# Relu attention by batches with one accumulator bank and preparations between its units; GpSimd's shifted copy in another order

## What was changed

Stage A goes batch by batch (eight heads of a batch, then the next), with one accumulator bank; the first product of a batch opens it and the last closes it, and VectorE takes the sum when the next batch begins. The values get a bank of their own. The stage starts when batch 0 is normalised and turned and the first half of the head products is there; the other batches' transposes, the router's logits, the transposes for stage B, the weight products and the first two projections of stage B stand behind units given by number. The descent runs two steps a unit in units 5 to 14, the choice in units 15 to 28. The loops over heads are written out, so that weights are read where they lie, without GpSimd's copy. Some loads are issued by ScalarE's queue. The W2C products behind the stage run in pairs on two banks. GpSimd's shifted copy takes all partitions first and the upper half is then written over, with a semaphore in place of two drains.

```diff
-        bv, o = part(stage, o, [PAIRS, D])
-        aq, o = part(stage, o, [HA, D])
-        ak, o = part(stage, o, [HA, D])
-        RT, o = part(stage, o, [B, RT_ROWS])
+        w2c_space = W2C[:].rearrange("p a b -> p (a b)")
+        bv, o = part(w2c_space, o, [PAIRS, D])
+        aq, o = part(w2c_space, o, [HA, D])
+        ak, o = part(w2c_space, o, [HA, D])
+        RT, o = part(w2c_space, o, [B, RT_ROWS])
...
-        J_GA, J_XNT, J_WV, J_XLNT, J_END = 0, 2, 6, 8, 12
-
-        STEP_HEADS = NITER // UNITS
+        NUA = B * HA
+        J_GA, J_XNT, J_WV, J_XLNT, J_END = (0, 2), (1, 3, 4, 5), (6, 7), (8, 9, 10, 11), 12
+        AT_XNT, AT_LOGITS, AT_WV, AT_XLNT, AT_G2, AT_NULL, AT_B = (None, 1, 2, 2), 3, 4, (5, 5, 6, 6), 8, 12, (28, 30)
+        DESCEND_FROM, STEPS_A_UNIT, CHOOSE_FROM = 5, 2, 15
...
-                pool.tensor_copy(vS[0:W, u % 2], vB[0:W, u % 2])
-                pool.drain()
-                pool.tensor_copy(vS[W:P, u % 2, 1:BLK], vB[W:P, u % 2, 0:BLK - 1]).then_inc(vS_in, 1)
-                pool.drain()
+                pool.tensor_copy(vS[:, u % 2, 1:BLK], vB[:, u % 2, 0:BLK - 1]).then_inc(vS_in, 1)
+                pool.wait_ge(vS_in, 2 * u + 1)
+                pool.tensor_copy(vS[0:W, u % 2], vB[0:W, u % 2]).then_inc(vS_in, 1)
...
-            def clear_sums(b):
-
-                pe.matmul(bank(b), identb[:], zerob[:], start=True, stop=False)
...
+            def a_y(k):
+                b, h = divmod(k, HA)
+                at_least(pe, y_in, k)
+                pe.wait_ge(prep_in, max(J_GA[h // 4], J_XNT[b]) + 1)
+                pe.matmul(bank(7), GA[:, h, :], xnT[:, b, :], start=True, stop=True).then_inc(y_out, 1)
+
+            def a_v(k):
+                b, h = divmod(k, HA)
+                at_least(pe, v_in, k)
+                if k == 0:
+                    pe.wait_ge(s_wv, 16)
+                for i in range(BLK):
...
+                    t = pe.matmul(ps[:, 3, q0:q1], vN[:, k % 2, m, :], simA[:, k % 2, s, at:at + q1 - q0],
+                                  start=(h == 0 and s == 0 and m == 0), stop=(h == HA - 1 and s == 2), skip_group_check=True)
+                if h == HA - 1 and s == 2:
+                    t.then_inc(pv_done, 1)
...
-            def close(b):
-
-                pe.matmul(bank(b), identb[:], zerob[:], start=False, stop=True).then_inc(pv_done, 1)
...
+            score_products(0)
+            pe.wait_ge(s_ident, 16)
+            turn_tokens(0, xn, s_xn, J_XNT[0])
+            a_y(0)
+            a_v(0)
+            for k in range(NUA):
+                a_scores(k, 0)
+                if k > 0:
+                    a_sums(k - 1, 2)
+                if k + 1 < NUA:
+                    a_y(k + 1)
+                a_scores(k, 1)
+                a_sums(k, 0)
+                if k + 1 < NUA:
+                    a_v(k + 1)
+                a_scores(k, 2)
+                a_sums(k, 1)
+                if k == 0:
+                    score_products(1)
+                for b in range(1, B):
+                    if k == AT_XNT[b]:
+                        turn_tokens(b, xn, s_xn, J_XNT[b])
+                if k == AT_LOGITS:
+                    route()
+                if k == AT_WV:
+                    turn_values(0)
+                    turn_values(1)
+                for b in range(B):
+                    if k == AT_XLNT[b]:
+                        turn_tokens(b, xh2, s_xh2, J_XLNT[b])
+                if AT_G2 <= k < AT_NULL:
+                    if k == AT_G2:
+                        pe.wait_ge(s_wc, 32)
+                        pe.wait_ge(prep_in, J_END)
+                    weight_pair(2 * (k - AT_G2), 0, cq, ck, (0, 1))
+                if k == AT_NULL:
+                    null_weights()
+                if k == AT_B[0]:
+                    pe.wait_ge(s_wq, 1)
+                    pe.wait_ge(w_in, W_NULL + 1)
+                if k in AT_B:
+                    b_project(AT_B.index(k))
+            a_sums(NUA - 1, 2)
...
-            def late_weights(n):
-
-                for j in (n, n + 1):
-                    pe.wait_ge(w_in, W_W2C + max(j - 1, W2C_IN_A))
-                    product(bank(6 + j % 2), j, cv, co).then_inc(w_out, 1)
-
-            pe.wait_ge(v_in, UNITS * HA)
             b_values(0)
+            pe.wait_ge(v_in, NUA)
+            pe.wait_ge(y_in, NUA)
+            pe.wait_ge(relu_in, 2 * NUA)
+            weight_pair(0, W_W2C, cv, co, (6, 7))
+            weight_pair(2, W_W2C, cv, co, (6, 7))
+            b_project(2)
             code_columns()
-            late_weights(0)
-            late_weights(2)
-            b_project(2)
-            late_weights(4)
-            late_weights(6)
+            weight_pair(4, W_W2C, cv, co, (6, 7))
...
+            heads = slice(0, HA // 2)
+            act.dma_start(aq[:, heads, :], dram["Wq"][heads].rearrange("h e d -> e h d")).then_inc(s_wa[0], 16)
+            act.dma_start(ak[:, heads, :], dram["Wk"][heads].rearrange("h e d -> e h d")).then_inc(s_wa[0], 16)
+            act.dma_start(wvT, dram["WvT"]).then_inc(s_wv, 16)
+            act.dma_start(causal[:], dram["causal"]).then_inc(s_causal, 16)
...
+                if DESCEND_FROM <= k < CHOOSE_FROM:
+                    descend(2 * (k - DESCEND_FROM), first=(k == DESCEND_FROM))
+                a_relu(k, 1)
+                if DESCEND_FROM <= k < CHOOSE_FROM:
+                    descend(2 * (k - DESCEND_FROM) + 1)
...
+            moments(0)
+            spread_of(0, BLK)
+            moments(1)
+            dve.wait_ge(s_ln, 1)
+            rsqrt_step(0, slice(0, BLK))
+            normalize(0)
+            moments(2)
+            moments(3)
+            spread_of(BLK, NB)
+            a_v(0)
+            dve.wait_ge(s_ln, 2)
+            rsqrt_step(0, slice(BLK, NB))
+            chosen_so_far = 0
+            for k in range(NUA):
+                a_diag(k)
+                b, h = divmod(k, HA)
+                if h == 0 and b > 0:
+                    sums(b - 1)
+                if k + 1 < B:
+                    normalize(k + 1)
+                if DESCEND_FROM <= k < CHOOSE_FROM:
+                    if k == DESCEND_FROM:
+                        dve.wait_ge(s_spread, 16 * WQ)
+                        dve.tensor_reduce(rsmax[:], RS[:], AX.X, ALU.max)
+                        dve.drain().then_inc(r_start, 1)
+                    else:
+                        descend(2 * (k - DESCEND_FROM))
+                    descend(2 * (k - DESCEND_FROM) + 1)
...
+                if k == 1:
+                    second_spreads()
+                    clear_logits()
+                if k == 2:
+                    dve.wait_ge(s_ln, 3)
+                    rsqrt_step(slice(1, 3), slice(0, NB))
+                if k == 3:
+                    second_normalize(0)
+                    second_normalize(1)
+                    take_logits()
+                if k == 4:
+                    second_normalize(2)
+                    second_normalize(3)
+                    rms_normalize(0)
+                if k == 5:
+                    rms_normalize(1)
+                if k == 6:
+                    rms_normalize(2)
+                if k == 7:
+                    rms_normalize(3)
+                if k == 13:
+                    swap_windows()
+                if k in (AT_B[0] + 1, AT_B[1] + 1):
+                    if k == AT_B[0] + 1:
+                        dve.wait_ge(w_in, W_NULL + 1)
+                    b_rope((k - AT_B[0]) // 2)
+
+
+            sums(B - 1)
```

More of the change, by code:

```diff
@@ L313, in build @@
         s_rtw = sem("s_rtw")
-        s_zero = sem("s_zero")
+        s_causal = sem("s_causal")
+        s_identb = sem("s_identb")
         s_wb = sem("s_wb")
@@ L622, in _ @@
             t.then_inc(s_wq, 1)
-            with pool.Fori(2, HA) as h:
-                head(h)
             def add(s):
                 k, qk = s % 2, s % 2
-                pool.wait_ge(sT_in, 2 if s == 0 else B)
+                pool.wait_ge(sT_in, B if s % 2 else B // 2)
                 pool.wait_ge(roped, 2 * (s + 1))
@@ L754, in job, with score_products @@
             def job(k):
[L755 to L767, removed]
+                at_least(pe, prep_in, k - 1)
+                return bank(k % 2)
+            def score_products(j):
                 pe.wait_ge(s_wa[j], 32)
-                to = job(J_GA + j)
+                to = job(J_GA[j])
                 for k in range(4):
@@ L773, in _, with turn_tokens, turn_values @@
                 t.then_inc(prep_out, 1)
[L774 to L777, removed]
+            def turn_tokens(b, tokens, turned, at):
+                to = job(at)
+                pe.wait_ge(turned, b + 1)
                 for k in range(BLK):
-                    t = pe.transpose(to[:, k * P:(k + 1) * P], xn[:, b * BLK + k, :], ident[:])
+                    t = pe.transpose(to[:, k * P:(k + 1) * P], tokens[:, b * BLK + k, :], ident[:])
                 t.then_inc(prep_out, 1)
[L781 to L788, removed]
+            def turn_values(j):
```

(263 more changed lines are left out.)

203 lines of the change are left out of this document (51 added, 152 removed).

## The program it belongs to

```python
xn = layernorm(x)
# branch 1: attention of 8 heads with relu in place of softmax
scores = einsum('bhne,bhme->bhnm', xn @ Wq, xn @ Wk)
sim = where(causal, relu(scores), 0) / n
s = xn + einsum('bhnm,bhmv->bnv', sim, xn @ Wv)
# branch 2: local attention in windows of 64 (16 heads), a router (20 steps of
# coordinate descent, then top-k), and attention among the routed tokens
g = silu(ffn(xn))
out = x + s * g
```

## Where the time went without the edit

| | before |
|---|---|
| median of 3 runs | 720.38 us (719.35 to 721.27) |
| the profiled execution's own time | 722.49 us |
| its span in the profile | 720.7 us |
| PE busy | 679.5 us (94%) |
| DVE busy | 483.0 us (67%) |
| ACT busy | 406.1 us (56%) |
| POOL busy | 261.6 us (36%) |
| chain that ended last, PE's share | 80% |

### Profiler output for the unedited kernel

One profiled execution on the slowest core, in us unless ns is written; L12 is line 12 of the kernel. 1 busy time (PEld: TensorE's weight loads), 2 busy tenths in 40 slices (PEclk: granted clock), 3 DMA queues, 4 the chain that ended last, 5 costly groups with the idle time before them and its releaser, 6 DMA issues.

```text
span 720.7 us, 16732 instructions
## 1 busy us (share of the span) xinstructions
PE 679.5 (94%) x5786; PEld 550.1 (76%) x5792; DVE 483.0 (67%) x1105; ACT 406.1 (56%) x1488; POOL 261.6 (36%) x382
## 2 busy tenths in 40 slices
PE   4899999999999989999999999899899999999795
PEld 3687888887887757787877877788688788788674
DVE  6533333338988678887787878547778777877672
ACT  3354444442221457777677677758666666756761
POOL 2130000000000479776777767214545344333110
PEclk9999999999999989999999999999899999999999
DMA  8802000000000232333333333212656555545432
GB/s 254 323 1 65 1 0 0 0 0 0 0 0 1 60 89 61 99 81 88 80 96 85 87 90 93 54 38 89 192 169 195 156 167 169 164 138 168 132 110 66
DMA packets 66619, 65.98 MB, mean 92 GB/s; under 512 B 12369, under 2 KB 52401, under 8 KB 65905
## 3 DMA queue, kind: packets, MB, share of 16 engines
q1 hardware_dynamic: 60320, 45.90, 23.2%
q0 software_dynamic: 6224, 19.14, 7.5%
HBM read 29.50 MB, written 18.61 MB: 67 GB/s over the span
## 4 chain that ended last, share of the span: by engine, by line
PE 80%; DVE 8%; ACT 4%; issue 3%; POOL 1%; DVEq 1%; SPq 1%; DMA 1%; ACTq 0%; POOLq 0%
PE ps L833 10%; PE ps L845 9%; PE ps L1160 7%; PE ps L894 7%; PE ps L1135 5%; PE ps L1094 5%; PE ps L1144 5%; PE ps L1017 4%; PE ps L820 4%; PE ps L814 4%; PE ps L965 4%; PE ps L1003 3%; PE ps L991 3%; PE ps L1030 3%; ACT stage L1388 2%
## 5 line engine op out<-in xcount | busy, mean ns | idle before, releaser
L1388 ACT ACTIVATE stage<-ps,nmB 128x128 f32<-128x128 f32 x256 | 91.6, 387 | 49.5 <-DVE nmB L1779 49.5
L1456 ACT ACTIVATE early<-ps,nmC 128x128 f32<-128x128 f32 (+1 forms) x224 | 77.7, 360 | 57.6 <-DVE nmC L1854 56.6
L641 POOL TENSOR_TENSOR early<-stage 128x512 f32<-128x512 f32 x64 | 88.6, 1406 | 54.5 <-DVE stage L1747 44.5
L845 PE MATMUL ps<-stage 128*128 128x128 f32 (+2 forms) x448 | 86.1, 321 | 1.4 <-DVE stage L1640 1.2
L833 PE MATMUL ps<-stage,early 128*128 128x128 f32 (+2 forms) x448 | 87.1, 323 | 0.0
L833 PEld LDWEIGHTS ps<-stage,early 128*128 128x128 f32 x448 | 66.0, 194 | 24.5 <-issue 15.5
L845 PEld LDWEIGHTS ps<-stage 128*128 128x128 f32 x448 | 65.5, 191 | 12.1 <-issue 1.9
L1635 DVE COPY stage<-ps 128x512 f32<-128x512 f32 x32 | 22.1, 692 | 70.6 <-PE ps L820 70.2
L1333 ACT ACTIVATE stage<-ps 128x512 f32<-128x512 f32 x64 | 31.4, 491 | 65.2 <-PE ps L833 65.2
L603 POOL COPY gscr<-early 128x128 f32 (+1 forms) x8 | 2.4, 294 | 167.9 <-PE ps L814 167.9
L894 PE MATMUL ps<-early 128*128 128x512 f32 x128 | 62.3, 610 | 0.3 <-DVE sT L1699 0.3
(11 more groups left out here) (216 smaller groups left out, 1476.4 us busy)
## 6 DMA issues: line engine op xcount, KB each, us to landing
early<-early SPq DMA_DIRECT2D x256, 64.0 KB, 2.0
early<-prows SPq DMA_DIRECT2D x128, 64.0 KB
prows<-stage POOLq DMA_DIRECT2D x24, 256.0 KB, 2.6
prows<-early POOLq DMA_DIRECT2D x24, 256.0 KB, 2.7
cos<-prows SPq DMA_DIRECT2D x64, 64.0 KB
krows<-stage POOLq DMA_DIRECT2D x8, 320.0 KB, 2.7
stage<-krows SPq DMA_DIRECT2D x32, 80.0 KB, 2.3
x<-in_x SPq DMA_DIRECT2D x4, 256.0 KB, 3.6
```

What stands on the lines that cost most here:

```text
L641: pool.tensor_tensor(to, a, b, (ALU.subtract, ALU.add)[f]).then_inc(rot_in, 1)
L845: t = pe.matmul(ps[:, b, q0:q1], vN[:, b % 2, m, :], simA[:, b % 2, s, at:at + q1 - q0], start=False, stop=False, skip_group_check=True)
L1388: t = act.activation(pB[:, u % 2, at, :], ps[:, 4 + h, i * P:(i + 1) * P], ACT.Exp, bias=nmB[:, u % 2, at:at + 1], accum_out=rsB[:, u % 2, ...
L1456: act.activation(pC[:, n % 2, hg, 0:m], ps[:, 5 + k, hg * P:hg * P + m], ACT.Exp, bias=nmC[:, k, hg:hg + 1], accum_out=rsC[:, k, hg:hg + 1])
```

## Forecast, written ahead of the run

TensorE was taken to bound the kernel where the change acts, with idle time to win at the start. 6.7 + 2 + 3 - 1.7 = 10 us gained, so 710.4 us, range 702 to 717.

## Measured

Slower: a run takes 5.8% more time than it did.

The changed kernel takes 761.62 us (median of 4 runs, 760.33 to 764.29) against 720.75 us; the ratio is 1.0575, 95% interval 1.0543 to 1.0607. It is 41 us slower. The profiled execution took 764.29 us, its span is 762.5 us.

What follows compares the result with a forecast made beforehand.

Steps and rivals of the forecast that it cites:

- GpSimd's copy was put off the path and given nothing: GpSimd's copy: claimed to be off the path, so the forecast gave it no gain.
- A unit of stage A at 6.14 us: Stage A: its own products fill each unit's 6.14 us; 32 units are 196 us, unchanged by batch order or bank.
- The first scores of stage A 15.7 us sooner: Start of stage A: first scores need only batch 0, there at 3.66, so they come near 12.5 us instead of 28.20.
- Work moved in between the units: Logits, transposes and half the head products, once before the first scores, are moved, not removed: together 9 us.
- the products with zeros: Eight products that opened and closed the accumulator banks go, winning about 2 us in all.
- old waits: Waits behind the first units' weight copies and at the stage's end: may give 3 us more.
- new waits: VectorE and ScalarE carry preparations and two descent steps a unit inside 6.14 us: costs 1 to 2 us.
- The way in which it would end slower: Descent steps delay relu and value copies 1.5 us a unit in units 5 to 14: about 724 us, slower 0.03.
- Stage B is bound by TensorE and starts earlier by what is won: Stage B: TensorE bounds it, so it only starts earlier, by the time won before it.

## Looking back

### Why the prediction was wrong

The change was forecast at 710.4 us (702 to 717), with slower at 3 in 100; it took 761.62 us.

**The step that failed: GpSimd's copy was put off the path and given nothing.** This is the main cause. The forecast said that GpSimd's copy is off the path and is worth nothing. In stage B the new shifted copy ends with a half-width instruction (64 of 128 partitions) that is followed at once by GpSimd's two additions. VectorE's product that normalises the probabilities, when it starts in that copy, is held until the second addition is done: up to 3.57 us instead of 0.69, in 14 of 64 products. TensorE waits 32.0 us for these products instead of 1.0. After nine of the 14 it then runs for a while at the lower clock of 1.2 GHz (the granted clock of the next 5 us is 0.66 to 0.71), and the same stage B work takes 247.0 instead of 229.6 us of busy time. Idle 29.6 us more and busy 17.4 us more make the 47 us by which the stage's window grew (285 against 238; by its events the stage grew 45.3 us). With the old copy put back alone the changed kernel took 716.62 us; the new copy alone in the kernel before made it 766.84 us; with one drain behind the second copy the changed kernel took 713.07 us, and with the second copy on all 128 partitions 712.39 us. The forecast asked whether GpSimd itself is on the path, and it is not (1% of the chain that ended last, before); it did not ask whom its instructions keep out and what parts them. One drain behind the second copy is enough to let VectorE in. That the free half of GpSimd runs ahead into the additions is inferred, not shown.

**The rest of the forecast, with the copy set aside,** was of the right sign and about twice too large. The changed kernel with the old copy was 4.3 us faster than the kernel before (720.89 to 716.62), not 10. With the new copy and a drain behind it, it was 7.8 us faster (713.07); about 3.5 of these are the copy's, to which the forecast gave nothing. Its terms:

- A unit of stage A at 6.14 us, filled by its own products and unchanged: right. The chain of waits after, one unit apart:

```profile
157.85 0.86 PE ps L781 x2
...
163.99 0.86 PE ps L781 x2
```

- The first scores of stage A 15.7 us sooner, at 12.5 us: mis-sized, and the main error in what was expected of the rest. They came at 16.93 instead of 28.20, 11.3 us sooner. The timeline of the start after:

```profile
4.78 0.87 DVE L1526 BATCH_NORM_STATS2 stats<-x 128x6 f32<-128x128 f32 x4 [4.78 <-DMA x<-in_x]
...
8.86 0.88 DVE L1526 BATCH_NORM_STATS2 stats<-x 128x6 f32<-128x128 f32 x4 [2.50 <-DMA x<-in_x]
...
10.60 1.11 DVE L1537 TENSOR_SCALAR sT<-x,mv,rs 128x128 f32<-128x128 f32 x4
...
11.86 1.09 PE L758 MATMUL ps<-ident,sT 128*128 128x128 f32 x4 [3.40 <-DVE sT L1537]
...
16.93 1.06 PE L801 MATMUL ps<-stage,early 128*128 128x128 f32 x8
```

  Batch 0 is there at 4.78, not 3.66; ScalarE's queue now loads beside it, and no run takes that alone. ScalarE had the inverse roots of batch 0 by 6.86, but VectorE's queue has the statistics of batch 1 ahead of the normalising, and its data came at 8.86, after 2.50 us of idle time. The forecast took batch 0's path as if nothing stood in its queue.
- Work moved in between the units, less the products with zeros and old waits, plus new waits: 9 - 2 - 3 + 1.7 = 5.7 us more than before between the first scores and stage B. Measured 5.9: up to stage B's first values it is 215.4 us (16.93 to 232.30) against 211.1 (28.20 to 239.32), 4.3 us more, and from there to stage B's windowed scores 13.9 us against 12.3, 1.6 us more. That the sum fits is luck. TensorE's busy time in this stretch grew by 4.8 us (221.0 to 225.7), not by 9 - 2 = 7; its idle time grew by 1.1 us (2.4 to 3.5), where the forecast had it fall by 3 - 1.7 = 1.3. With 2.4 us idle in all there were no 3 us of old waits to win. The two measured terms give 11.3 - 5.9 = 5.4 us, by which stage B began sooner. The products with zeros were not measured by themselves.
- The way in which it would end slower was sought in the descent's steps holding up the relu. That did not happen: in the changed kernel TensorE was busy nearly without a break from the first scores to the end of stage A (start:end, length, PE, PEld, DVE, ACT, POOL, granted clock, DMA share, GB/s):

```profile
17.00:232.00 215.00, 214.11 (x1395) 173.20 (x1395) 126.27 (x315) 80.97 (x181) 10.28 (x15) 1.00 0.10 37
```

- "Stage B is bound by TensorE and starts earlier by what is won": its start came 5.4 us sooner. In the changed kernel VectorE's held products bounded a part of it. With the hold removed it took about as long as the 239.9 us before: 240.4 us with the old copy, 238.2 with a drain behind the new one, 236.3 with the full-width copy.

### What to carry to other kernels

A drain or a wait on GpSimd is not only a cost: where VectorE has operations with two SBUF inputs on the critical path, look at how GpSimd's instructions follow each other before you take it away, and see whether a half-width one now runs straight into longer full-width ones. What helped here was one break behind the last half-width instruction (one drain: 713 us instead of 762), or the same instruction at full width (712 us, where the result may allow it; here it did not). When an engine's mean duration for one unchanged shape rises while its median stays, look for what the other engine was doing in the long cases; and look at the granted clock behind a TensorE wait, which can cost as well.

### What the runs showed of the hardware

- A VectorE product with two SBUF inputs (128x512 f32) that starts in a half-width GpSimd copy followed at once by two additions was held 2.88 us beyond its 0.69, up to the end of the last addition; all 14 that started in such a copy took 3.13 to 3.57 us. With the copy on 128 partitions, or with a drain behind it (0.39 us between copy and additions in the place shown), it was held 0.42 us beyond its 0.69 us, and none of 21 and 17 such products took more than 1.12 us.
- A product that started 1.04 us into the two additions was held to the end of the second (2.00 us) where they followed the half-width copy at once, and took 0.79 us at nearly the same point where 0.31 us lay between.
- A GpSimd copy of 512 f32 columns took 0.61 us on 64 partitions and on 128 in the places shown.
- The gap between GpSimd's two copies, with a drain between them, was 0.12 to 0.14 us in 12 of 32 units of the kernel before and 1.07 to 2.39 us in the others; what makes the difference was not looked into. With a wait on the first copy's semaphore it was 0.05 to 0.07 us.
- After one wait of 2.19 us TensorE's granted clock was 0.68 and 0.65 in the next two windows (2 and 3 us long) and 1.00 in the one behind them. Such a fall followed nine of 14 waits; after the five others, of 2.08 us each, the clock stayed at 1.00, though it fell behind some waits of that length too.
